# Ranking in three column blocks with one-hot stationary counts, resident expert weights, and expert 0's last chunk behind expert 7

### What does this kernel compute?

```python
def _route(tokens, router_w):
    capacity = int(math.ceil(T / E * CAPACITY_FACTOR))
    probs = jax.nn.softmax(tokens @ router_w.T, axis=-1)
    top1_idx, top1_prob = jnp.argmax(probs, axis=-1), jnp.max(probs, axis=-1)
    order = jnp.lexsort((-top1_prob, top1_idx))
    ...
    keep = jnp.zeros((T,), bool).at[order].set(pos_in_group < capacity)
    return jnp.where(keep, top1_idx, 0)        # dropped tokens go to expert 0
...
for e in range(E):
    h = jax.nn.relu(tokens @ W1[e] + b1[e])
    y = h @ W2[e] + b2[e]
    out = out + jnp.where((final_e == e)[:, None], y, 0.0)
```

### What was edited?

Expert weights get a place each (`w1`, `w2` of 8 instead of 2) and are loaded once, ahead of the first mixture. The counts hold the one-hot rows of a tile (widened to 32 columns) as TensorE's stationary operand and move the 512-column comparison results; the counts, now laid out expert by token, are copied to SBUF by VectorE (`evacuate`) and turned back by four matmuls (`turned`). The column blocks are 1024, 512 and 512 wide, so there are 48 compares, three `evacuate` and three `places`, and the scatters of tiles 0 to 7, 8 to 11 and 12 to 15 each wait for their own block. Between the counts there are four iterations of expert 0 instead of six. Its last chunk is left out there and worked out on TensorE behind expert 7; VectorE's additions of expert 0 to x (`keep0`) go chunk by chunk.

```diff
+BLOCKS = [(0, 8, 2, 0), (8, 12, 3, 0), (12, 16, 2, 2)]
+BUSY = (9, 21, 31, 39)
+LAST = NCH - 1
+GR = 32
...
-        ohb = sb("ohb", [P, NT, E], BF16)
+        ohb = sb("ohb", [P, NT, GR], BF16)
...
+        cntT = ranking[:, 2 * TOK:2 * TOK + CH]
+        y_last = ranking[:, 2 * TOK + CH:2 * TOK + 2 * CH].rearrange("p (t d) -> p t d", d=D)
+
+        w1, w2 = sb("w1", [D, E, FF]), sb("w2", [P, E, FC * D])
...
+            def weights(e):
+                sp.dma_start(w1[:, e, :], a["W1"][e]).then_inc(w_in[min(e, 1)], 16)
+                sp.dma_start(w2[:, e, :].rearrange("p (c d) -> p c d", c=FC), a["W2"][e].rearrange("(c p) d -> p c d", p=P)).then_inc(w_in[min(e, 1)], 16)
+
+            weights(0)
             for f in range(2):
                 sp.dma_start(ex_in[f][0:SLOTS, :], a["empty"]).then_inc(zeroed[f], 16)
                 sp.dma_start(ex_out[f][0:TOK, :], a["zeros"]).then_inc(zeroed[f], 16)
+                if f == 0:
+                    for e in range(1, E):
+                        weights(e)
...
+                for e in range(4, E):
+                    sp.wait_ge(S["gt"], e - 3)
+                    sp.wait_ge(S["number"], e - 3)
+                    tokens(e)
...
+                    for n, block in enumerate(BLOCKS):
+                        if t == block[0]:
+                            pool.wait_ge(S["slot"], n + 1)
...
+                for i in range(FC * LAST, FC * NCH):
+                    relu0(i)
...
+                def keep0(c):
+
+                    for t in range(TPC):
+                        i = TPC * c + t
+                        of = y_sb[:, i, :] if c < LAST else y_last[:, t, :]
+                        ins = V.scalar_tensor_tensor(x[:, i, :], of, at_zero[:, i:i + 1], x[:, i, :], ALU.mult, ALU.add)
+                    return ins
...
-                    first = TPB * n
-                    own = min(max(t - first, 0), TPB) * P
-                    rest_at = own + (P if t // TPB == n else 0)
+                    first, last = BLOCKS[n][0:2]
+                    own = min(max(t - first, 0), last - first) * P
+                    rest_at = own + (P if first <= t < last else 0)
+                    wide = P * (last - first)
                     if u >= 4:
                         dve.wait_ge(S["count"], u - 3)
-                    mine, their = before[:, u % 4], prow[:, T * n:T * (n + 1)]
+                    mine, their = before[:, u % 4, 0:wide], prow[:, P * first:P * last]
                     if own > 0:
                         ins = V.tensor_scalar(mine[:, 0:own], their[:, 0:own], prob[:, t:t + 1], None, ALU.is_lt)
-                    if rest_at < T:
+                    if rest_at < wide:
                         ins = V.tensor_scalar(mine[:, rest_at:], their[:, rest_at:], prob[:, t:t + 1], None, ALU.is_le)
-                    if t // TPB == n:
+                    if rest_at > own:
                         ins = V.scalar_tensor_tensor(mine[:, own:rest_at], their[:, own:rest_at], prob[:, t:t + 1], earlier[:], ALU.subtract, ALU.is_lt)
                     ins.then_inc(S["before"], 1)
...
+                def evacuate(n):
+
+                    first, last, of, row = BLOCKS[n]
+                    rows = slice(GR * row, GR * (row + (last - first) // TPC))
+                    dve.wait_ge(S["count"], NT * (n + 1))
+                    V.tensor_copy(cntT[rows], bank[of][rows, :]).then_inc(S["count_v"], 1)
+
                 def places(n):
 
-                    h = slice(TPB * n, TPB * (n + 1))
-                    dve.wait_ge(S["count"], NT * (n + 1))
-                    step(V.tensor_tensor(ex[:, h], bank[2 + n][:, 0:TPB * E].rearrange("p (t e) -> p t e", e=E), oh[:, h], ALU.mult))
+                    first, last, of, _ = BLOCKS[n]
+                    h = slice(first, last)
+                    dve.wait_ge(S["count_T"], n + 1)
+                    step(V.tensor_tensor(ex[:, h], bank[of][:, 0:(last - first) * E].rearrange("p (t e) -> p t e", e=E), oh[:, h], ALU.mult))
...
-                for u in range(NB * NT):
+                for u in range(len(BLOCKS) * NT):
                     compare(u)
-                    if u == NT + 2:
-                        places(0)
-                    if u == 31:
-                        y0(0)
-                places(1)
+                    if u >= NT and u % NT == 2:
+                        evacuate(u // NT - 1)
+                    if u >= NT and u % NT == 4:
+                        places(u // NT - 1)
+                evacuate(len(BLOCKS) - 1)
+                places(len(BLOCKS) - 1)
 
                 step(V.tensor_scalar(at_zero[:], nz[:], -1.0, 1.0, ALU.mult, ALU.add))
-                for c in range(1, NCH):
+                for c in range(LAST):
                     y0(c)
-                dve.wait_ge(S["ysb0"], NCH)
-                for t in range(NT):
-                    ins = V.scalar_tensor_tensor(x[:, t, :], y_sb[:, t, :], at_zero[:, t:t + 1], x[:, t, :], ALU.mult, ALU.add)
+                    dve.wait_ge(S["ysb0"], c + 1)
+                    ins = keep0(c)
                 ins.then_inc(S["x0"], 1)
...
+                y0(LAST)
+                dve.wait_ge(S["ysb0"], LAST + 1)
+                keep0(LAST).then_inc(S["x0"], 1)
+                dve.wait_ge(S["x0"], 2)
...
+                def hidden0(i):
+
+                    c, k = i // FC, i % FC
+                    if i == 0:
+                        pe.wait_ge(S["lg"], 1)
+                        pe.wait_ge(w_in[0], 32)
+                    if i >= 2:
+                        pe.wait_ge(S["r0"], i - 1)
+                    mm(bank[4 + k % 2], w1[:, 0, P * k:P * (k + 1)], xcols(c), start=True, stop=True).then_inc(S["h0"], 1)
+
+                def out0(c, t):
+
+                    if t == 0:
+                        pe.wait_ge(S["r0"], FC * (c + 1))
+                        if c == 2:
+                            pe.wait_ge(S["ysb0"], 1)
+                        if c == LAST:
+                            pe.wait_ge(S["yg"], E - 2)
+                    for k in range(FC):
+                        ins = mm(bank[6 + c % 2 if c < LAST else 6][:, D * t:D * (t + 1)], hT[:, c % 2 if c < LAST else 0, k, P * t:P * (t + 1)], w2[:, 0, D * k:D * (k + 1)],
+                                 start=k == 0, stop=k == FC - 1)
+                    if t == TPC - 1:
+                        ins.then_inc(S["y0"], 1)
...
+                    if i < FC * LAST:
+                        hidden0(i)
+                    if i >= FC:
+                        out0(i // FC - 1, i % FC)
...
                 def counts(u):
 
                     n, t = u // NT, u % NT
+                    first, last, to, row = BLOCKS[n]
                     pe.wait_ge(S["before"], u + 1)
-                    for i in range(TPB):
-                        ins = mm(bank[2 + n][:, E * i:E * (i + 1)], before[:, u % 4, P * i:P * (i + 1)], ohb[:, t, :], start=t == 0 and i == 0, stop=t == NT - 1, skip_group_check=True)
+                    if n >= 2 and t == 0:
+                        pe.wait_ge(S["slot"], n - 1)
+                    for g in range((last - first) // TPC):
+                        ins = mm(bank[to][GR * (row + g):GR * (row + g + 1), :], ohb[:, t, :], before[:, u % 4, CH * g:CH * (g + 1)], start=t == 0, stop=t == NT - 1, skip_group_check=True)
                     ins.then_inc(S["count"], 1)
+
+                def turned(n):
+
+                    first, last, of, row = BLOCKS[n]
+                    pe.wait_ge(S["count_v"], n + 1)
+                    groups = (last - first) // TPC
+                    rows = slice(GR * row, GR * (row + groups))
+                    pick = ident[rows, rows].rearrange("p (g e) -> p g e", e=GR)[:, :, 0:E]
+                    to = bank[of][:, 0:(last - first) * E].rearrange("p (g i e) -> p i g e", g=groups, e=E)
+                    for i in range(TPC):
+                        ins = mm(to[:, i], cntT[rows, P * i:P * (i + 1)], pick, start=True, stop=True, skip_group_check=True)
+                    ins.then_inc(S["count_T"], 1)
...
-                for u in range(NB * NT):
+                for u in range(len(BLOCKS) * NT):
                     counts(u)
-                    if u % 8 == 1 or u >= NT and u % 4 == 1:
+                    if u >= NT and u % NT == 2:
+                        turned(u // NT - 1)
+                    if u in BUSY:
                         expert0(done)
                         done += 1
-                for i in range(done, FC * (NCH + 1)):
+                turned(len(BLOCKS) - 1)
+                for i in range(done, FC * NCH):
                     expert0(i)
...
+                for k in range(FC):
+                    hidden0(FC * LAST + k)
+                for t in range(TPC):
+                    out0(LAST, t)
```

More of the change, by code:

```diff
@@ L137, in build @@
         before = ranking[:, TOK:2 * TOK].bitcast(BF16).rearrange("p (b t) -> p b t", b=4)
-        w1, w2 = sb("w1", [D, 2, FF]), sb("w2", [P, 2, FC * D])
+        cntT = ranking[:, 2 * TOK:2 * TOK + CH]
```

(46 more changed lines are left out.)

### What does the profiler show before the change?

How to read it: one execution, slowest core, us unless ns; L and a number is a source line. 1 busy time by engine, 2 the same in 40 slices (tenths; PEclk the granted TensorE clock), 3 DMA queues, 4 the chain that set the end, 5 groups by cost and what they waited for, 6 DMA issues and landing times.

```text
span 437.8 us, 10337 instructions
## 1 busy us (share of the span) xinstructions
PE 329.2 (75%) x4342; PEld 241.3 (55%) x4342; DVE 226.4 (52%) x638; ACT 178.4 (41%) x369; POOL 122.0 (28%) x147
## 2 busy tenths in 40 slices
PE   0765798888867787689999960680697689999940
PEld 0433466666645584467868750320684467777840
DVE  5369877777711617994171114238717993231112
ACT  4461167666774453013263311656252013264300
POOL 7321100000040230066214463600200066224460
PEclk9898579999998957589999995596556589999995
DMA  8999500120039300011235416000000011244316
GB/s 208 173 204 202 117 5 5 32 58 9 5 107 312 89 0 0 2 32 43 68 100 166 125 59 201 0 0 0 0 1 1 1 38 38 76 150 145 116 36 195
DMA packets 36446, 34.17 MB, mean 78 GB/s; under 512 B 6208, under 2 KB 31344, under 8 KB 36240
## 3 DMA queue, kind: packets, MB, share of 16 engines
q1 hardware_dynamic: 34032, 29.10, 25.5%
q0 software_dynamic: 2368, 4.41, 3.1%
HBM read 21.62 MB, written 9.86 MB: 72 GB/s over the span
## 4 chain that ended last, share of the span: by engine, by line
PE 51%; DVE 28%; ACT 9%; DMA 4%; issue 3%; POOL 2%; SPq 2%; POOLq 0%; DVEq 0%
PE psum L1080 7%; PE psum L1060 6%; PE psum L925 5%; PE psum L1013 5%; DVE stacks L713 5%; DVE stacks L711 4%; PE psum L871 4%; PE psum L1004 4%; ACT split L442 3%; DVE negm L590 3%; PE psum L884 3%; PE psum L838 3%; ACT xn L401 3%; PE psum L852 2%; PE psum L827 2%
## 5 line engine op out<-in xcount | busy, mean ns | idle before, releaser
L442 ACT ACTIVATE split<-psum 128x384 f32<-128x384 f32 (+1 forms) x128 | 54.1, 474 | 35.6 <-PE psum L884 35.5
L590 DVE TENSOR_REDUCE negm<-psum 128x4 f32<-128x768 f32 (+1 forms) x64 | 56.4, 918 | 15.6 <-PE psum L884 15.5
L373 POOL DMA_INDIRECT ex_out<-yg,number x42 | 39.4, 939 | 63.3 <-DVE yg L767 54.1
L368 POOL DMA_INDIRECT ex_in<-xn,slot_i x32 | 33.7, 1053 | 75.8 <-DVE slot_i L730 67.3
L474 ACT ACTIVATE stacks<-psum,b 128x512 f32<-128x512 f32 x32 | 22.0, 687 | 69.4 <-PE psum L1004 69.4
L871 PE MATMUL psum<-band,eye 64*64 64x256 bf16 x448 | 36.2, 311 | 15.8 <-ACT split L442 8.6
L827 PE MATMUL psum<-ident,xn 128*128 128x128 f32 x64 | 17.2, 422 | 38.9 <-ACT xn L401 38.9
L884 PE MATMUL psum<-stacks 64*64 64x192 bf16 (+1 forms) x1024 | 45.1, 262 | 0.2 <-issue 0.2
L491 ACT ACTIVATE stacks<-psum,b 128x320 f32<-128x320 f32 x56 | 29.5, 527 | 34.2 <-PE psum L1060 33.8
L1080 PE MATMUL psum<-w,stacks 128*128 128x128 f32 (+1 forms) x336 | 42.6, 280 | 0.0
L401 ACT ACTIVATE xn<-x,ln_shift,ln_rstd 128x128 f32<-128x128 f32 x64 | 26.3, 483 | 39.7 <-DVE ln_shift L555 39.5
(11 more groups left out here) (146 smaller groups left out, 497.0 us busy)
## 6 DMA issues: line engine op xcount, KB each, us to landing
w<-in_W SPq DMA_DIRECT2D x32, 256.0 KB, 3.1
stacks<-split SPq DMA_DIRECT2D x24, 128.0 KB, 4.2
stacks<-split SPq DMA_DIRECT2D x12, 256.0 KB, 6.7
ex_in<-in_empty SPq DMA_DIRECT2D x2, 1128.8 KB, 9.4
stacks<-ex_out SPq DMA_DIRECT2D x8, 256.0 KB, 3.7
xg<-ex_in SPq DMA_DIRECT2D x28, 64.5 KB, 2.1
x<-in_x SPq DMA_DIRECT2D x4, 256.0 KB, 3.4
stacks<-in_zero_row SPq DMA_DIRECT2D x2, 512.0 KB, 7.8
```

What stands on the lines that cost most here:

```text
L368: nc.gpsimd.indirect_dma_start(ex_in[f], bass.IndirectOffsetOnAxis(ap=slot_i[:, t:t + 1], axis=0), xn[:, t, :], None).then_inc(S["scattere ...
L373: nc.gpsimd.indirect_dma_start(ex_out[f], bass.IndirectOffsetOnAxis(ap=number[0:m, e, j:j + 1], axis=0), yg[0:m, e % 2, j, :], None).then_ ...
L442: nc.scalar.activation(prT[:, b % RING, c, 2 * r:2 * (r + 1), cols], got[:, :, cols], ACT.Exp).then_inc(exp_ok, 1)
L590: V.tensor_reduce(negm[:, (b // 2) % 2, b % 2, :, 2 * c:2 * (c + 1)], psum[:, 2 * (u % 2):2 * (u % 2) + 2, 0:2 * KEYS].rearrange("p r (g k ...
```

### How fast was the old version?

| what | us |
|---|---|
| median of 3 runs (lowest to highest) | 442.4 (441.84 to 442.94) |
| the profiled execution | 439.57 |
| its span | 437.8 |
| busy in the span: PE, DVE, ACT, POOL | 329.2, 226.4, 178.4, 122.0 |
| second mixture: first compare starts | 334.23 |
| second mixture: last compare ends | 362.44 |
| second mixture: first scatter of its second block starts (POOL) | 365.54 |
| second mixture: TensorE ends expert 0, turns the gathered tokens of expert 1 | 381.10 |
| second mixture: VectorE adds the bias of expert 7 | 418.31 |
| second mixture: VectorE adds the first chunk that came back | 434.02 |

### Did it help?

Slower: a run takes 4.3% more time than it did.

| | before | after |
|---|---|---|
| median, us (runs, lowest to highest) | 442.67 (4, 441.84 to 443.87) | 463.94 (4, 457.83 to 469.89) |
| the profiled execution, and its span | 439.57, 437.8 | 469.89, 468.0 |

The ratio is 1.0432, with a 95% interval of 1.0327 to 1.0538: the change makes the kernel about 21 us slower. Each stretch ends where the next begins; the times are read from the timelines.

The account below looks back on a forecast made before the run. Each mixture was taken as bound by VectorE in the ranking, then by TensorE from expert 0 through 7. Net 2.4 us later per mixture: 442.4 + 4.8 - 0.8 = 446.4 us, 8 times in 10 between 440.5 and 450.0.

Parts of the forecast that it names:

- The terms that made the sign: Per mixture: last compare 4.7 us later, 1.3 us of waiting and turning behind it, 3.6 us less of expert 0 left.
- The smaller blocks and the extra pass over the places: VectorE's ranking, per mixture: about 1.6 us more for 512-column compares, 1.75 us for one more pass over the places.
- TensorE's counting was taken not to be the limit: In the ranking VectorE was busy 26.66 of 27.00 us, TensorE only 20.01, so cheaper counts would give little there.
- the 4.7 that were forecast: Per mixture, the last compare ends about 4.7 us later: 1.6 for smaller compares, 3.1 for two evacuations and one more pass.
- the forecast's terms: Behind the last compare: about 1.3 us more for third evacuation and turning, 3.6 us less for expert 0's remaining work.
- the 12 us it was put at: Behind expert 7: a wait of about 12 us for returning results, into which the last chunk's 8 us of TensorE fits.
- The 0.8 us that were to come back in the first mixture: First mixture: VectorE's earlier additions take away some 0.8 us of waiting.
- Gathered tokens before TensorE is free: Behind the ranking: four remaining scatters instead of eight make up for later slots, so gathered tokens come before TensorE is free.
- Resident weights: nothing, as forecast: Loading weights once takes away loads that nothing on the path waited for; no term in the sum.
- the 4.0 that were forecast: Whole kernel: 4.8 us later over both mixtures, less 0.8 us of waiting in the first, from 442.4 to 446.4 us.

### Why the direction was right and the size was not

The main cause of the 21 us is the ranking: in an experiment that left the change as it is and only moved the loads of the experts' weights, from ahead of the first ranking into it, the stretch from first compare to first gathered token grew by 8.7 and 8.6 us in the two mixtures, 17.3 of the 21.0 us between the profiled spans. In it the last compare ends 9 to 11 us later, because VectorE has more to do and, which was not forecast, now waits for TensorE.

- **Slower, by some 4 us: the sign was right, the size was not.** 446.4 us was forecast, with 450.0 as the upper end; 463.9 was measured. The terms that made the sign held, as the next points show; a wait was missing among them.
- **VectorE's own work was sized about right.** The smaller blocks and the extra pass over the places were put at 3.3 us, and 1.4 for two evacuations. With the old counts in three blocks, which need no evacuation, the last compare ended at 36.0 and 36.7 us instead of 28.4 and 28.2; taking off 4.4 and 5.1 us of waits leaves 3.2 and 3.4.
- **The step that failed: TensorE's counting was taken not to be the limit, and the sum has no wait of VectorE for TensorE in it.** Ahead of the last compare VectorE waited 6.1 us for TensorE in each mixture (in mixture 2: 3.9 and 0.9 for counts, 1.3 for the counts turned back), where it had waited for nothing; with the loads moved it was 6.2 and 4.0. With 28.2 us before and the 4.7 that were forecast, 6.1 makes 39.0 in mixture 2; 39.1 was measured. The waits have two sources. The counts, called cheaper, are dearer: 38.7 us of TensorE's busy time for both mixtures instead of 20.2, and not for want of clock, as with matmuls added to hold the granted clock at 1.00 they still took 37.5. And TensorE takes its work in order: an iteration of expert 0 took 3.6 to 3.7 us at half the clock, and the ring of four buffers between compares and counts covers only 1.6 us of compares of 512 columns, where it had covered 2.7 us of 1024. At a granted clock of 1.00 (mixture 2, loads moved) an iteration took 2.0 us, and VectorE still waited 1.2. The second source weighs more: old counts in three blocks leave it alone, and 4.4 and 5.1 us of waits (the whole kernel took 455.4 us); new counts in two blocks, of 1024 columns each, leave 0.4 and 0.6 us of waits (455.1 us).
- **What is left of expert 0 behind the ranking was sized right at the full clock only.** From the last compare to the first gathered token 16.2 us follow from the forecast's terms (18.5 before, 1.3 for evacuating and turning, less 3.6). It was 16.5 in mixture 1, and 19.8 in mixture 2 (18.2 with the loads moved). There the granted clock fell behind the ranking, to 0.52 while the counts were turned and 0.50 for 3.7 us after it: the turning took 1.87 us instead of 1.05, a hidden matmul (the first of expert 0's two layers) 2.00 instead of 0.86.
- **The last chunk does not quite fit behind expert 7, as the wait there was shorter than the 12 us it was put at.** Two times in the table of the kernel before were misread: 418.31 us is the bias of expert 6 and 434.02 the last chunk that came back. Its timeline has the bias of expert 7 at 421.31 and the first chunk at 430.81 (the rows stand below this list), so that VectorE waited 8.8 us. The moved chunk keeps TensorE for 8.5 us (about 8 was forecast), and VectorE then adds it for 1.9 before it takes the first returned chunk, 10.3 us after the start of expert 7's bias instead of 9.5. Mixture 1 loses 0.8 us by it, and the end of the kernel nothing, as the last returned chunk ends it. The 0.8 us that were to come back in the first mixture were 0.5 (40.4 us of experts 1 to 7 instead of 40.9).
- **Gathered tokens before TensorE is free: so in the changed kernel, and only because its ranking is late.** With two blocks and the old counts TensorE was ready 43.6 us after the first compare of mixture 2, but the tokens came at 45.5, 1.2 us earlier than TensorE took them before; in mixture 1, where one scatter lasted 5.85 us, they came at 49.7, later than before. So of the 7 us of expert 0 taken from this place 1.2 at most were won, and more was lost behind the wait: experts 1 to 7 took 44.5 us instead of 40.4 in mixture 2. Of these 4.1 us the second expert's tokens, waited for too, make 1.0, and the first sixteen matmuls of the experts, at the lower clock, 2.7. The Trainium skill, on its page "TensorE: Matmul & The Clock Gate" (section "HAM oscillation — how this bites in real kernels"), describes waits for a DMA behind which TensorE is throttled again; the trace agrees, with sixteen matmuls in 7.23 us behind the waits and in 4.51 where there is none.
- **Resident weights: nothing, as forecast.** Alone they gave 441.6 us, a ratio of 0.9997 (0.996 to 1.0035).

VectorE behind expert 7 in the kernel before, from its timeline (L767 adds the bias, L773 a returned chunk):

```profile
421.31 0.68 DVE L767 TENSOR_TENSOR yg<-psum,b 128x128 f32<-128x128 f32 x3 [2.32 <-PE psum L1080]
...
430.81 1.42 DVE L773 TENSOR_TENSOR x<-x,stacks 128x512 f32<-128x512 f32 x2 [8.82 <-DMA stacks<-ex_out]
```

In the profile with the loads moved the span grew by 17.0 us more than the 4.0 that were forecast. VectorE's waits make 10.2 of it, the stretch ahead of the first compare 2.6, the slower pieces behind the last compares 2.3, the chunk behind expert 7 and VectorE's additions 1.1, and the selective scan, which scatters as much, 0.8.

The parts do not add. Against 463.9 us for the whole change, old counts in three blocks gave 455.4, new counts in two blocks 455.1, old counts in two blocks 452.7, and with the chunk and its iterations moved back as well 441.6. Three chains run side by side from the first compare: VectorE's compares, TensorE's queue, and scatters with the gather behind them. With one shortened, the next ends last. How the chunk moved back alone would do beside the new ranking was not tried. Open is also the 2.6 us ahead of the first compare: TensorE waits there 2.3 us for nothing recorded with the loads moved, 1.0 to 3.5 in the other kernels with the chunk moved, and 0.2 or nothing in the kernel before and with the resident weights alone. The first compare scattered from 170.7 to 178.9 us over the profiles, and came at 175.4 with the resident weights alone, which took no longer in all.

### What carries over to other kernels?

Busy shares do not say what an engine can take on: before trading many short matmuls for few long ones, price both by the rows at the clock of that stretch, and look how many microseconds of the producer the ring behind it covers while the consumer does something else. Halving a block cut that cover here from 2.7 to 1.6 us, below the 2.0 us that one iteration of the other work took even at the full clock. And before work is moved off an engine's path, read when the next input would have come: here it came 1.2 us ahead of the old end at best, and behind 3.0 us of waits the first sixteen matmuls took 2.7 us longer at the lower clock.

### What did the runs show of the hardware?

The old counts, of eight moving columns, cost the same at either clock: in the kernel before 32 took 1.04 us at a granted clock of 0.50, and 16 took 0.54 at 1.00, some 33 ns each. For the long ones, of 512 columns, it matters where their output goes: at a granted clock of 1.00 three into one strip of 32 partitions took 0.82 us (three blocks, loads moved), and eight that alternate between two strips took 1.04 (two blocks, new counts). The two rows, each from its own timeline, each with its results ready in time:

```profile
373.55 0.82 PE L1051 MATMUL psum<-stacks,ohb 128*32 128x512 bf16 x3
```

```profile
199.64 1.04 PE L1050 MATMUL psum<-stacks,ohb 128*32 128x512 bf16 x8
```

So the blocks of 512, which write one strip each, also lost the overlap that the block of 1024 has: over both mixtures the same number of matmuls kept TensorE busy for 38.7 us in three blocks and for 26.4 in two.

The Trainium skill, page "TensorE: Matmul & The Clock Gate", section "Wait — 56ns, not 53.3ns?", puts the time from start to start of a matmul at its columns by the clock, and never below about 25 ns; the trace agrees, as its 33 ns lie just above that floor at either clock. The section "Part 3: Packing small matmuls — row/col tiling" of that page of the Trainium skill has matmuls in different strips run side by side; the eight in 1.04 us agree.

TensorE also stayed at the lower of its two clocks, 0.50 or 1.2 GHz, through a stretch in which it was busy 9.17 of 13.00 us (old counts, three blocks):

```profile
356.70:369.70 13.00, 9.17 (x84) 5.91 (x85) 10.52 (x36) 1.38 (x2) 6.73 (x6) 0.50 0.08 27
```
